# Experts' overflow in units of 64 tokens, and the openings of a cross-attention and of a routing head put in another order

### Which function is being tuned?

```python
x = x + xattn(ctx, ctx, layernorm(x), mask, Wv, Wk, Wq, Wo, bo)
x = x + attn(layernorm(x), past_states, ...)
# experts: E, F = 14, 1024
logits = x @ gate_w.T
probs = softmax(logits)
top2_p, top2_i = top_k(probs, 2)
w = top2_p / maximum(top2_p.sum(-1), 1e-10)
hh = gelu(einsum('nd,edf->nef', x, w1) + b1)      # exact GELU
all_out = einsum('nef,efd->ned', hh, w2) + b2
moe_out = w[:, 0:1] * all_out[n, top2_i[:, 0]] + w[:, 1:2] * all_out[n, top2_i[:, 1]]
result = clip(x + moe_out, -100.0, 100.0)
```

### What does the change do?

The overflow of the experts is listed in units of 64 tokens (up to 8 units, three of one expert), and a further job takes two units, of any experts, side by side like the pairs; at most 4 such jobs are laid out. A further job loads 8 MB, in the buffers and on the semaphores of the pairs. Within the further jobs, tokens of the next one are no longer selected and gathered before it is known that it comes. The list is computed after the selection for the second pair instead of before it. In the routing head and at the end of the self-attention, TensorE runs products whose results are not used, and the Gelu function is called once on a constant before its first use. In the opening, x comes in two transfers, the evacuation of the transposed tokens is shared by two engines, an exponential is called once on a constant, the scores of the first probe are kept as those of tile 0, and peak, shift and bias of the first half are made before those of the second. The diff, cut to its core:

```diff
@@ -317,8 +319,9 @@
...
             pool.memset(den, 0.0).then_inc(S["den_zero"], 1)
-            pool.wait_ge(S["peak"], PASSES * 2)
-            pool.partition_all_reduce(shift[:], peak[:], P, RMAX).then_inc(S["shift"], 1)
+            for n in range(PASSES):
+                pool.wait_ge(S["peak"], 2 * (n + 1))
+                pool.partition_all_reduce(shift[:, n], peak[:, n], P, RMAX).then_inc(S["shift"], 1)
             pool.wait_ge(S["flag"], 1)
@@ -332,14 +335,20 @@
...
             norm.scalar(act)
+            act.wait_ge(S["ones"], 1)
+            act.activation(mbias[:, 0:1], ones[:, 0:1], ACT.Exp)
+            act.wait_ge(S["tokT"], 1)
+            act.activation(tok[:, GP:CT], tok_ps[:, GP:CT], ACT.Copy).then_inc(S["tokE"], 1)
             act.wait_ge(S["q"], 1)
             act.activation(qt[:, 0:GP], three[:, 1, 0], ACT.Copy, scale=SCALE).then_inc(S["qE_act"], 1)
-            act.wait_ge(S["bias"], PASSES * 2)
+            act.wait_ge(S["bias"], 2)
...
                     at = slice(tile, tile + 1) if isinstance(i, int) else bass.ds(tile, 1)
+                    if isinstance(i, int) and tile == NT:
+                        act.wait_ge(S["bias"], 2 * PASSES)
                     wait(act, S["pv"], tile - SLOTS + 1)
@@ -439,27 +448,36 @@
...
             dve.tensor_copy(bd_qk[:], acc[:, 0, 0:P]).then_inc(S["bd_qkE"], 1)
-            dve.wait_ge(S["x_in"], 16)
+            dve.wait_ge(S["x_in"], 16 * QT)
             norm.vector(dve, link)
             dve.wait_ge(S["tokT"], 1)
-            dve.tensor_copy(tok[:], three[:, 0, 0:2].rearrange("p b g q -> p (b g) q")).then_inc(S["tokE"], 1)
+            dve.tensor_copy(tok[:, 0:GP], tok_ps[:, 0:GP]).then_inc(S["tokE"], 1)
             dve.wait_ge(S["q"], 1)
...
             top_of = peak[:].rearrange("p n b -> p (n b)")
-            for n in range(PASSES):
-                dve.wait_ge(S["probe_sc"], n + 1)
+            def peaks(n):
                 for b, part in enumerate((acc if n else one, three[:, n])):
...
                                       ALU.max).then_inc(S["peak"], 1)
-            dve.wait_ge(S["hide"], 1)
-            dve.wait_ge(S["shift"], 1)
-            for n in range(PASSES):
+            def biases(n):
+                dve.wait_ge(S["shift"], n + 1)
                 for pair in range(2):
...
                                       ALU.subtract).then_inc(S["bias"], 1)
+            dve.wait_ge(S["score"], 2)
+            peaks(0)
+            dve.wait_ge(S["hide"], 1)
+            biases(0)
+            dve.wait_ge(S["probe_sc"], 1)
+            peaks(1)
+            biases(1)
             dve.wait_ge(S["den_zero"], 1)
@@ -553,13 +571,12 @@
...
-            scores(0, 0, False).then_inc(S["probe_sc"], 1)
+            scores(0, 0, True)
             pe.wait_ge(S["probe_in"], 16)
...
             last.then_inc(S["probe_sc"], 1)
-            pe.wait_ge(S["peak"], PASSES * 2)
@@ -593,7 +610,10 @@
...
                     wait(pe, S["exp"], 2 * (U * i + u) - 1)
-                    scores(u, n, True)
+                    if isinstance(i, int) and U * i + u == 1:
+                        pe.wait_ge(S["peak"], 2 * PASSES)
+                    if not (isinstance(i, int) and U * i + u == 0):
+                        scores(u, n, True)
                     values_of(i, u - LAG)
@@ -1219,6 +1239,8 @@
...
             gate_products(range(CT, 2 * CT))
+            for _ in range(2):
+                pe.matmul(bank[:, 2], ones[:], ones[:][:, None, :].to_broadcast([P, CT, P]), start=True, stop=True)
             pe.wait_ge(S["flag"], 1)
@@ -1272,8 +1294,10 @@
...
     PAIRS = NE // 2
-    MORE = (2 * SQ) // (HALF + 1)
-    VE = 2 * NE
+    BLOCKS = SQ // HALF - 1
+    UNITS = 2 * SQ // (HALF + 1) + 1
+    MORE = UNITS // 2
+    VE = BLOCKS * NE
     hidden = "p (t f) -> p t f"
@@ -1295,19 +1319,20 @@
...
     before = mem.sb("before", [P, P])
-    chosen = mem.sb("chosen", [P, QT, 2, NE])
+    chosen = mem.sb("chosen", [P, QT, BLOCKS, NE])
     place = mem.sb("place", [P, QT, NE])
-    place_v = mem.sb("place_v", [P, QT, 2, NE])
+    place_v = mem.sb("place_v", [P, QT, 1 + VE])
     limit = mem.sb("limit", [VE, 4])
     over = mem.sb("over", [VE, 2])
-    second = mem.sb("second", [VE, MORE])
-    extra = mem.sb("extra", [1, 3 * MORE], I32)
+    second = mem.sb("second", [VE, UNITS])
+    extra = mem.sb("extra", [1, 3 * UNITS], I32)
     to_place = mem.sb("to_place", [P, 2, QT, P])
...
     hid = mem.sb("hid", [P, FT, P])
+    junk = mem.sb("c_junk", [P, 1])
     y = mem.sb("y", [P, D])
@@ -1333,10 +1357,15 @@
...
     def wanted(eng, n):
-        return eng.value_load(extra[0:1, 2 * MORE + n:2 * MORE + n + 1], min_val=0, max_val=1)
-    def expert_of(eng, n):
-        return eng.value_load(extra[0:1, n:n + 1], min_val=0, max_val=NE - 1)
+        at = 2 * UNITS + 2 * n
+        return eng.value_load(extra[0:1, at:at + 1], min_val=0, max_val=1)
+    def expert_of(eng, n, x):
+        at = 2 * n + x
+        return eng.value_load(extra[0:1, at:at + 1], min_val=0, max_val=NE - 1)
+    def half(x):
+        return slice(x * HALF, (x + 1) * HALF)
@@ -1356,10 +1385,14 @@
...
                 with sp.If(wanted(sp, n)):
-                    e = expert_of(sp, n)
-                    sp.wait_ge(S["second"], PAIRS - 1 if n < 2 else PAIRS + n - 1)
-                    sp.dma_start(w1[2 + n % 2], w1v[e]).then_inc(x_in[n % 2], 16)
-                    sp.dma_start(w2[2 + n % 2], w2v[e]).then_inc(x_in[n % 2], 16)
+                    i = PAIRS + n
+                    pair = [expert_of(sp, n, x) for x in range(2)]
+                    sp.wait_ge(S["up"], 2 * (i - 1))
+                    for x in range(2):
+                        sp.dma_start(w1[2 * (i % 2) + x], w1v[pair[x]]).then_inc(w1_in[i % 2], 16)
+                    sp.wait_ge(S["second"], i - 1)
+                    for x in range(2):
+                        sp.dma_start(w2[2 * (i % 2) + x], w2v[pair[x]]).then_inc(w2_in[i % 2], 16)
                     further(n + 1)
@@ -1386,6 +1419,7 @@
...
                                accum_out=one[:, m, 1:2]).then_inc(S["p"], 1)
+            act.activation(junk[:], ones[:, 0:1], ACT.Gelu)
             act.wait_ge(gate_in, 32)
@@ -1423,11 +1457,11 @@
...
                     job = PAIRS + n
-                    e = expert_of(act, n)
+                    pair = [expert_of(act, n, x) for x in range(2)]
+                    if n:
+                        own_tokens(job, job % 2)
                     raw_half(job)
-                    if n + 1 < MORE:
-                        own_tokens(job + 1, (job + 1) % 2)
-                    gelu(job, [(slice(0, P), bass.ds(e, 1))])
+                    gelu(job, [(half(x), bass.ds(pair[x], 1)) for x in range(2)])
                     result(job)
@@ -1511,38 +1545,46 @@
...
                 link(dve.tensor_scalar(limit[:, 0:1], row_no[0:VE], float(NE) - 0.5, None, ALU.is_gt))
-                link(dve.tensor_scalar(limit[:, 1:2], limit[:, 0:1], float(P), HALF + 0.5, ALU.mult, ALU.add))
+                for n in range(2, BLOCKS):
+                    link(dve.scalar_tensor_tensor(limit[:, 0:1], row_no[0:VE], float(n * NE) - 0.5, limit[:, 0:1],
+                                                  ALU.is_gt, ALU.add))
+                link(dve.tensor_scalar(limit[:, 1:2], limit[:, 0:1], float(HALF), HALF + 0.5, ALU.mult, ALU.add))
                 link(dve.tensor_scalar(limit[:, 2:3], limit[:, 0:1], -float(NE), row_no[0:VE, 0:1], ALU.mult, ALU.add))
-                for n in range(2):
-                    link(dve.tensor_scalar(place_v[:, :, n], place[:], -float(HALF + P * n), None, ALU.add))
+                link(dve.tensor_scalar(limit[:, 3:4], row_no[0:VE], 1.0, None, ALU.add))
+                link(dve.memset(place_v[:, :, 0:1], -1.0))
+                for n in range(BLOCKS):
+                    at = slice(1 + n * NE, 1 + (n + 1) * NE)
+                    link(dve.tensor_scalar(place_v[:, :, at], place[:], -float(HALF * (n + 1)), None, ALU.add))
                 jobs(dve.tensor_scalar(over[:, 0:1], small[0:VE, C_COUNT:C_COUNT + 1], limit[:, 1:2], None, ALU.is_gt))
...
                 jobs(dve.tensor_copy(over[:, 1:2], small[0:VE, C_COUNT + 1:C_COUNT + 2]))
-                jobs(dve.tensor_scalar(second[:], count_to[0:VE, 0:MORE], over[:, 1:2], over[:, 0:1], ALU.is_equal,
+                jobs(dve.tensor_scalar(second[:], count_to[0:VE, 0:UNITS], over[:, 1:2], over[:, 0:1], ALU.is_equal,
                                        ALU.mult))
                 dve.wait_ge(S["counted"], 3)
-                dve.tensor_copy(extra[:], small[0:1, C_LIST:C_LIST + 3 * MORE]).then_inc(S["extra"], 1)
+                dve.tensor_copy(extra[:], small[0:1, C_LIST:C_LIST + 3 * UNITS]).then_inc(S["extra"], 1)
...
             back(0)
-            list_further()
             for i in range(PAIRS - 1):
...
                 back(i + 1)
+                if i == 0:
+                    list_further()
...
                 job = PAIRS + n
```

(84 more changed lines are left out.)

### What does the profiler show before the change?

One profiled execution on the slowest core, in us unless ns is written; L12 is line 12 of the kernel. 1 busy time (PEld: TensorE's weight loads), 2 busy tenths in 40 slices (PEclk: granted clock), 3 DMA queues, 4 the chain that ended last, 5 costly groups with the idle time before them and its releaser, 6 DMA issues. The chain is left out here.

```text
span 1423.2 us, 39242 instructions
## 1 busy us (share of the span) xinstructions
PE 1310.0 (92%) x15594; PEld 697.6 (49%) x15594; DVE 1052.0 (74%) x508; ACT 1024.1 (72%) x1450; POOL 22.9 (2%) x20
## 2 busy tenths in 40 slices
PE   4999999999999799999999999989999899599998
PEld 2555555555555455555555555545464454344443
DVE  4999999999999899999999999832624565421101
ACT  2999999999999799999999999701210773132221
POOL 2000000000000000000000000000200000000000
PEclk8999999999999999999999999999999999699999
DMA  6445444445444344444444544250100300999990
GB/s 248 145 135 156 149 137 156 149 136 155 147 139 155 118 151 134 156 151 135 156 150 136 156 148 137 74 172 30 32 0 0 120 2 2 339 343 397 399 355 17
DMA packets 101239, 214.12 MB, mean 150 GB/s; under 512 B 9647, under 2 KB 10159, under 8 KB 101181
## 3 DMA queue, kind: packets, MB, share of 16 engines
q1 hardware_dynamic: 101180, 213.32, 45.4%
HBM read 212.76 MB, written 0.52 MB: 150 GB/s over the span
## 5 line engine op out<-in xcount | busy, mean ns | idle before, releaser
L470 DVE TENSOR_TENSOR rk<-rk,probs 128x4096 f32<-128x4096 f32 x194 | 858.4, 4425 | 23.2 <-ACT probs L349 16.1
L349 ACT ACTIVATE probs<-sc_three,bias 128x1536 f32<-128x1536 f32 x392 | 606.5, 1547 | 0.0
L539 PE MATMUL sc_one<-qt,kt 32*128 32x256 f32 x1572 | 446.8, 403 | 52.1 <-ACT probs L347 47.4
L539 PE MATMUL sc_three<-qt,kt 32*128 32x256 f32 x4716 | 452.2, 403 | 0.0
L569 PE MATMUL acc<-probs,nat 128*32 128x256 f32 x6272 | 421.5, 386 | 6.3 <-DVE raw L487 6.3
L539 PEld LDWEIGHTS sc_one<-qt,kt 32*128 32x128 f32 x1572 | 262.8, 185 | 237.4 <-ACT probs L347 213.5
L347 ACT ACTIVATE probs<-sc_one,bias 128x512 f32<-128x512 f32 x392 | 271.8, 693 | 9.8 <-PE sc_three L539 9.7
L539 PEld LDWEIGHTS sc_three<-qt,kt 32*128 32x128 f32 x4716 | 278.6, 185 | 0.0
L569 PEld LDWEIGHTS acc<-probs,nat 128*32 128x32 f32 x6272 | 164.1, 109 | 205.4 <-issue 131.7
L846 ACT ACTIVATE rk<-b_bank,brk_c 128x512 f32<-128x512 f32 x16 | 11.0, 685 | 113.2 <-PE b_bank L1086 113.2
L358 ACT ACTIVATE x_junk<-msk 128x256 f32<-128x256 int32 x198 | 84.3, 426 | 0.0
(11 more groups left out here) (251 smaller groups left out, 863.2 us busy)
## 6 DMA issues: line engine op xcount, KB each, us to landing
kt<-in_ctx_k SPq DMA_DIRECT2D x196, 256.0 KB, 2.7
nat<-in_ctx_v SPq DMA_DIRECT2D x196, 256.0 KB, 3.1
w<-in_w SPq DMA_DIRECT2D x16, 2048.0 KB, 18.2
msk<-in_mask_c SPq DMA_DIRECT2D x66, 384.0 KB, 3.1
rk<-in_w SPq DMA_DIRECT2D x8, 2048.0 KB, 16.7
wr<-in_w SPq DMA_DIRECT2D x4, 2048.0 KB, 13.8
past<-in_w SPq DMA_DIRECT2D x4, 2048.0 KB, 17.7
past<-in_past_t SPq DMA_DIRECT2D x1, 2048.0 KB, 16.6
```

Source lines behind the costliest of these rows:

```text
L349: act.activation(probs[:, u % SLOTS, 1:HG], three[:, u % 2], ACT.Exp, bias=bias[:, 1, at]).then_inc(S["exp"], 1)
L470: dve.tensor_tensor(into, into, probs[:, u % SLOTS:u % SLOTS + 2], ALU.add).then_inc(S["den"], 1)
L539: return pe.matmul(out, keys[rows], qt[rows, of], start=True, stop=True, tile_position=(HD * j, 0))
```

### What were the times without the change?

| what | value |
|---|---|
| time, median of 3 runs | 1426.59 us (1423.07 to 1427.11) |
| time of the profiled execution | 1425.05 us, span 1423.2 us |
| TensorE matmul (PE), busy | 1310.0 us, 92% |
| VectorE (DVE), busy | 1052.0 us, 74% |
| ScalarE (ACT), busy | 1024.1 us, 72% |
| GpSimd (POOL), busy | 22.9 us, 2% |
| read from memory | 212.76 MB, 150 GB/s over the span |
| chain that ended last, by line | PE L1635 4%, PE L1619 4%, PE L1604 2%, PE L1643 1%, POOLq L1341 1% |

### Faster or slower?

The edit hardly moved the run time (-0.25%).

| what | before | after |
|---|---|---|
| time, median | 1425.78 us (1423.07 to 1427.23, 7 runs) | 1421.1 us (1420.03 to 1424.09, 7 runs) |
| ratio, 95% interval | | 0.9975 (0.9966 to 0.9984) |
| profiled execution, span | 1425.05 us, 1423.2 us | 1424.09 us, 1422.2 us |
| first exponential of the cross-attention | 28.21 us | 23.39 us |
| flag at the end of the cross-attention | 930.9 us | 927.5 us |

The kernel became faster by 0.25%, 3.6 us by the ratio, where 29 us were forecast. The profiled execution after the change is the slowest of its seven; spans of 1418.0 us occur too.

The account below looks back on a forecast made before the run. TensorE was taken to set the time in the experts, from the first product to the end: 1426.6 - 20.5 - 5 - 4 + 0.5 = 1397.6 us; likeliest 1397, 8 times in 10 between 1391 and 1407.

Parts of the forecast that it names:

- two experts had between 65 and 128 tokens: Experts: two jobs before most likely mean two such experts, so two units of 64 tokens fit in one job.
- removed one job of 18.5 us and a gather of 2.0: Experts, after the seven pairs: one further job and the gather for a job that never comes go, 20.5 us.
- the way to the other side: Experts, head and opening: an expert over 128 tokens, fillers delay the head, opening's gain lost; about 1429 us; slower: 0.01.
- 5 us for a second job whose gather and selection nothing covers: Experts, within the way to the other side: three units need two jobs, the second's gather and selection exposed, 5 us.
- weights that are needed one job earlier: Further jobs: both weight pairs are needed one job earlier, transfers end just before a second product; 0.5 us charged.
- The routing head and the first pair, forecast at -5 us: Experts' start: gathers, counting products, a VectorE wait and early Gelu table give about 7 us, less 2 for the list.
- Filler products were to keep the clock up: Routing head, behind GpSimd's iota: fillers keep the clock up, so gathers of 3.80 us become like the later 1.78.
- an early load of the Gelu table: Experts' start: loading the Gelu table early is part of the about 7 us gained with gathers, counting products and a wait.
- the list was to cost 2 us: First pair: the list of further jobs is now waited for ahead of the first second product, costing 2 us.
- GpSimd's iotas hide what is gained before them: Routing head: iota holds VectorE until 1229 us, so faster transposes and logits before it gain nothing.
- the first gather was to fall by 1.8 us: First pair: one of two gathers taking 3.80 us against 1.78 later, counted in the about 7 us.
- The opening, forecast at -4 us: Cross-attention opening: halving work before the first exponential and loading its table early saves about 4 us, none taken back later.

Follow-up runs that it names:

- the whole experts' part alone: Kernel before with the new routing head, units of 64 tokens, list, jobs and fillers, but the old opening: 1423.14 us, ratio 0.9987 (0.9979 to 0.9996).

### Why was the prediction wrong?

**The main cause: the number of further jobs stayed at two.** 29 us were forecast and 3.6 came. The prediction took from two further jobs that two experts had between 65 and 128 tokens, and removed one job of 18.5 us and a gather of 2.0. One expert has 140 tokens and another 75, three units of 64; at two units per job that is two jobs again. With the third unit taken away (all tokens beyond 128 of an expert left out), one further job ran and the kernel took 1399.5 us, against 1421.1 with it; the further jobs themselves took 17.1 us instead of 36.7. So the price of a job was about right and its removal was not: 20.3 of the 25 us that the forecast promised too much are this. A trace with two jobs fits two experts with little overflow as well as one with much, and the prediction put other counts only into the way to the other side instead of giving it a fair share of the range. That way had just this case, three units in two jobs, and 5 us for a second job whose gather and selection nothing covers. The case came and the 5 us didn't: 0.6 us of waiting showed.

**Nor did the two jobs get shorter.** They took 36.9 us before and 36.7 after. The gather for a job that never comes is gone, 2.0 us. Against it stand 0.3 us for a longer gather and 0.6 us of waiting for its evacuation, as nothing covers it now (in the old order it lay between two products); about 0.4 us in all four products, as 32 half-wide ones take up to 0.15 us longer than 16 full ones (7.02 against 6.87 us); and 0.35 us before the last second product. That makes up all but a few tenths of the gather.

**Transfers.** For weights that are needed one job earlier the prediction charged 0.5 us, and 0.35 us showed. The changed kernel moves 8.4 MB more, since the fourth, empty unit loads an expert too, and the chain of waits gives 48 us near its end (1358.0 to 1406.1) to transfers and their queue. The list of waits has 0.2 us of TensorE for them. With 3.4 MB of the empty half's weights left out the kernel took 1419.9 us, 1.2 us less with intervals that overlap (the further jobs 0.4 us less), and not the 8.5 us that these bytes take at 399 GB/s. The transfers are just in time, no more: with the head made 3.3 us shorter (the iotas made early), TensorE waited 1.3 us for weights.

**The routing head and the first pair, forecast at -5 us.** Filler products were to keep the clock up and shorten both first gathers, an early load of the Gelu table was to help, and the list was to cost 2 us. That GpSimd's iotas hide what is gained before them held: the transposes fell from 1.97 to 1.09 us and the logits from 3.56 to 1.93, and the mask behind the iotas came 12.6 us into the experts instead of 11.6. Behind them the step failed: the first gather was to fall by 1.8 us, and fell by 0.8 (3.79 to 2.96; 2.4 to 3.4 us in the four other kernels that have that filler) behind a filler that itself takes 1.71 us on the chain. The second gather did fall by 1.8 us and the wait before it went. From its end to the second product nothing was gained: the table load, 1.28 us on the chain before, is gone, but the list took its place, 4.1 us where it was 3.8. And the list leaves TensorE idle for 2.2 of 3.6 us, and the product behind it ran at a clock of 0.81, 8.78 us instead of 7.09. The prediction had 2 us for the list's wait and nothing for the clock after it; with a list shorter by 0.7 us (the kernel that leaves out the third unit) the clock held at 1.00 and the product took 7.09 us. Net, the first pair gained 1.2 us, and the whole experts' part alone took the kernel from 1425.2 to 1423.1 us. The Trainium skill, in "TensorE: Matmul & The Clock Gate", section "What's actually happening", says that the throttled state is the default, that activity lifts it and idleness brings it back; this case agrees, with the clock 1.00 before the list and 0.81 behind it. Without any filler products the kernel took 1419.3 us (ratio 0.9959, 0.9946 to 0.9973), so the times show no worth of theirs, though in the trace the first pair took 25.6 us without them and 23.9 with them; what they are worth stays open.

**The opening, forecast at -4 us.** Halving the work ahead of the first exponential and loading its table early was to save 4 us, of which nothing would be taken back. The saving came, 4.8 us at the first exponential; 1.6 us of it were taken back at once, as tile 1's scores wait for the second probe's maxima, and the lead was 3.2 to 3.4 us from the second tile on. Alone, the new opening took the kernel from 1425.2 to 1421.7 us (ratio 0.9979, 0.9969 to 0.9989). It is most of the measured gain.

### What carries over to other kernels?

How much work a data-dependent part saves is a matter of counts, and a trace of the old grouping often doesn't give the new one: two old jobs could be two, three or four new units. Count the data before costing the jobs, or give each count its own time.

A wait put on TensorE can cost its own length and then the slower clock of the product behind it, here 8.78 us for what takes 7.09. Filler products can stand on the chain themselves, here for 1.71 us, and a gain in the trace (1.5 us) need not show in the times.

The chain of waits names what came last, not what it cost. Before blaming a long piece on it, look up how long the bottleneck engine waited there: 24.34 us of transfer on the chain, 0.2 us of waiting.

### What did the hardware show that was not expected?

GpSimd reached its first instruction in the experts, a small iota, 10.6 to 12.2 us after its queue had entered the block, in all seven kernels that have it there, with nothing in the profile that it waited for. The three iotas themselves take 0.5 us. Moved to the opening, behind the reductions that make the shift, they cost more than they gave: there GpSimd's second instruction came 7.1 us later than in the changed kernel (8.53 against 1.43 us), again with nothing named. Why more GpSimd instructions behind it should delay an early one wasn't tested, nor was what the queue does in the 10.6 to 12.2 us.

With the iotas in the opening, a two-element tensor_scalar of VectorE, 0.17 us elsewhere, took 6.37 us beside GpSimd's memset and ended with it (15.86 and 15.83 us). The kernel before has a small case of it: such an instruction took 1.21 us and ended at 8.76 us, the memset at 8.73. Two-input instructions ran at 0.16 us beside the same memset, just ahead of the 6.37 us. The Trainium skill, "SBUF — State Buffer", section "Who interferes with whom", says that the two engines share a pair of ports as an exclusive lock, that a tensor_scalar can enter a two-port mode, which contends for it, that the engine that comes second then blocks for the whole of the other's instruction, and that an instruction with two inputs contends with GpSimd's reads and not with one that only writes. A memset only writes, and all these rows agree; the mode itself no row shows.

One and the same stretch, the self-attention from the flag to the experts, unchanged but for two filler products at its end, took 285.0 to 289.1 us in eight profiled executions. A lead of 3 us can vanish in it in one trace and be there in the times.
